# Last layer norm in a VectorE row with uneven roots and a split store, and value products whole where no scores stand beside

## The diff under test

It changes four things.

- In the steps in which no maxima scores are left (step 2 of group 6 and later), the value product is issued whole, after the fourth score, and no longer as two halves after the second and the fourth.
- In the last of the 8 units, `largest`, `inverse_scale` and `scale` follow each other directly on VectorE; the residual and the statistics of tile 3 come behind them.
- The root of ScalarE and the reciprocal of VectorE cover tiles 0 to 5 and tiles 6 and 7, where they covered 0 to 3 and 4 to 7; the last multiply-adds of tiles 4 and 5 are woven between the centring of tiles 6 and 7.
- The store of the second sequence is cut in two, two tiles each.

```diff
+EARLY = NT + 2
...
-            for b in range(B):
-                sp.wait_ge(S[f"ln_y{b}"], NT)
-                sp.dma_start(out_d[b], x4[:, b]).then_inc(stored, 16)
-            sp.wait_ge(stored, 16 * B)
+            sp.wait_ge(S["ln_y0"], NT)
+            sp.dma_start(out_d[0], x4[:, 0]).then_inc(stored, 16)
+            sp.wait_ge(S["ln_y1"], 2)
+            sp.dma_start(out_d[1][:, 0:2, :], x4[:, 1, 0:2]).then_inc(stored, 16)
+            sp.wait_ge(S["ln_y1"], NT)
+            sp.dma_start(out_d[1][:, 2:NT, :], x4[:, 1, 2:NT]).then_inc(stored, 16)
+            sp.wait_ge(stored, 16 * 3)
...
                     tile(g, c, 1)
-                    values(back // NT, back % NT, 0)
+                    if n < 8 * G:
+                        values(back // NT, back % NT, 0)
                     tile(g, c, 2)
...
                     tile(g, c, 3)
-                    values(back // NT, back % NT, 1)
+                    values(back // NT, back % NT, 1 if n < 8 * G else None)
...
-            def layer_norm_root(b):
-                act.wait_ge(S["mv_done"], NT * (b + 1))
-                act.activation(mv[:, b, :, 1], mv[:, b, :, 1], ACT.Sqrt, bias=eps[:, 1:2]).then_inc(S["ln_root"], 1)
+            def layer_norm_root(n, end):
+                act.wait_ge(S["mv_done"], end)
+                variance = mv[:, :, :, :].rearrange("p b t c -> p (b t) c")[:, n:end, 1]
+                act.activation(variance, variance, ACT.Sqrt, bias=eps[:, 1:2]).then_inc(S["ln_root"], 1)
...
-            layer_norm_root(0)
+            layer_norm_root(0, EARLY)
             for t in range(NT):
                 first_scaled(t)
-            layer_norm_root(1)
+            layer_norm_root(EARLY, B * NT)
...
-            def inverse_root(b):
-                dve.wait_ge(S["ln_root"], b + 1)
-                dve.reciprocal(ln_rstd[:, b, :], mv[:, b, :, 1]).then_inc(S["ln_inv"], 1)
-
-            def layer_norm():
-                inverse_root(1)
-                dve.wait_ge(S["ln_inv"], 2)
-                dve.wait_ge(S["ln_w1"], NT)
-                dve.wait_ge(S["shift_ready"], 2)
-                for t in range(NT):
-                    dve.scalar_tensor_tensor(x4[:, 1, t, :], xnorm[:, 1, t, :], ln_rstd[:, 1, t:t + 1], shift[:, 1, :],
-                                             ALU.mult, ALU.add).then_inc(S["ln_y1"], 1)
+            def inverse_root(n, end):
+                dve.wait_ge(S["ln_root"], 1 if n == 0 else 2)
+                dve.reciprocal(ln_rstd[:, :, :].rearrange("p b t -> p (b t)")[:, n:end],
+                               mv[:, :, :, :].rearrange("p b t c -> p (b t) c")[:, n:end, 1]).then_inc(S["ln_inv"], 1)
+
+            def layer_norm(t):
+                dve.wait_ge(S["ln_inv"], 1 if NT + t < EARLY else 2)
+                if t == 0:
+                    dve.wait_ge(S["ln_w1"], 1)
+                    dve.wait_ge(S["shift_ready"], 2)
+                else:
+                    dve.wait_ge(S["ln_w_late"], t)
+                dve.scalar_tensor_tensor(x4[:, 1, t, :], xnorm[:, 1, t, :], ln_rstd[:, 1, t:t + 1], shift[:, 1, :],
+                                         ALU.mult, ALU.add).then_inc(S["ln_y1"], 1)
...
-            for n in range(B * NT):
+            for n in range(B * NT - 1):
...
+            gated_unit(7)
+            largest(7)
+            inverse_scale(7)
+            scale(7)
+            down_residual(3)
             last_quantised_T()
+            statistics(3)
+            mean_and_variance(3)
             down_residual(4)
...
             mean_taken_off(5)
-            inverse_root(0)
+            inverse_root(0, EARLY)
             down_residual(6)
             statistics(6)
             down_residual(7)
...
             mean_taken_off(6)
             mean_and_variance(7)
+            layer_norm(0)
             mean_taken_off(7)
-            layer_norm()
+            layer_norm(1)
+            inverse_root(EARLY, B * NT)
+            layer_norm(2)
+            layer_norm(3)
```

More of the change, by code:

```diff
@@ L208, in build @@
             x1_done x2_done x3_done cond_ready xb_done cols_ready cols_mm root_done rstd_done   o_rinv x2b_done
-            gates_applied out_scaled q_scaled l0_out down_tr down_T_ready newton newton_pool sq_tok amax_done inv_done scale_done deq_done bn_done mv_done ln_root ln_inv  ln_w0 ln_w1 ln_centred""".split()
+            gates_applied out_scaled q_scaled l0_out down_tr down_T_ready newton newton_pool sq_tok amax_done inv_done scale_done deq_done bn_done mv_done ln_root ln_inv  ln_w0 ln_w1 ln_w_late ln_centred""".split()
         S = {n: sem(n) for n in names}
@@ L1600, in mean_taken_off @@
                 dve.scalar_tensor_tensor(xnorm[:, b, t, :], x4[:, b, t, :], mv[:, b, t, 0:1], w_sq[:, :],
-                                         ALU.subtract, ALU.mult).then_inc(S["ln_w1"], 1)
-            def inverse_root(b):
-                dve.wait_ge(S["ln_root"], b + 1)
-                dve.reciprocal(ln_rstd[:, b, :], mv[:, b, :, 1]).then_inc(S["ln_inv"], 1)
-            def layer_norm():
-                inverse_root(1)
-                dve.wait_ge(S["ln_inv"], 2)
-                dve.wait_ge(S["ln_w1"], NT)
-                dve.wait_ge(S["shift_ready"], 2)
-                for t in range(NT):
-                    dve.scalar_tensor_tensor(x4[:, 1, t, :], xnorm[:, 1, t, :], ln_rstd[:, 1, t:t + 1], shift[:, 1, :],
-                                             ALU.mult, ALU.add).then_inc(S["ln_y1"], 1)
+                                         ALU.subtract, ALU.mult).then_inc(S["ln_w_late"], 1)
+            def inverse_root(n, end):
[11 more added lines that the diff above has]
+                                         ALU.mult, ALU.add).then_inc(S["ln_y1"], 1)
             def quantised_down_weights():
```

## What the kernel has to compute

```python
x = x + up                                        # a conditioned bottleneck
x = x + a_alpha * attention(ada_rmsnorm(x, t))    # 16 heads of 8: softmax(scale * q k^T) v
x = x + f_alpha * swiglu(ada_rmsnorm(x, t))
h = x * (scale * rsqrt(mean(x*x) + EPS))
val, gate = split(h @ up_w.T)
h = val * gelu(gate)
s = 127 / clip(max|h|)                            # per token
y = (round(h * s) / s) @ weight_quant(down_w).T + x
out = (y - mean) * rsqrt(var + EPS) * weight + bias
out = (out + tanh(cond @ lin_w.T + lin_b)) * weight + bias
```

## The kernel as it stood

| what | value |
|---|---|
| time, median of 3 runs | 201.97 us |
| the profiled execution's time | 202.0 us |
| its span | 200.1 us |
| TensorE busy | 178.2 us (89%) |
| VectorE busy | 147.9 us (74%) |
| ScalarE busy | 135.4 us (68%) |
| GpSimd busy | 56.9 us (28%) |
| chain that ended last, by engine | TensorE 63%, VectorE 21%, ScalarE 6%, DMA 4% |
| TensorE busy, 127.66 to 137.00 us | 9.34 of 9.34 us, granted clock 1.00 |
| VectorE busy, 190.00 to 197.60 us | 7.04 of 7.60 us |

### Profiler output for the unedited kernel

The page is one execution under the profiler, slowest core; times in us unless marked ns, Lnnn a source line. Parts: engine busy times, 40 slices in busy tenths (PEclk is TensorE's granted clock), DMA queues, the critical chain, the costliest instruction groups (busy, mean ns, idle before and its releaser), DMA issues.

```text
span 200.1 us, 3896 instructions
## 1 busy us (share of the span) xinstructions
PE 178.2 (89%) x1321; PEld 89.6 (45%) x1321; DVE 147.9 (74%) x273; ACT 135.4 (68%) x302; POOL 56.9 (28%) x153
## 2 busy tenths in 40 slices
PE   0699889989999998998989899899999999999940
PEld 0344756544433243543434334364446665744520
DVE  2668535897676999787897999659947733399994
ACT  2030477889778677887878978858763466769891
POOL 8997100076310111111103111105400223011663
PEclk9999999999999999999999999999999999999995
DMA  4999605993998000000000000000000000000002
GB/s 145 355 391 331 225 11 181 272 223 108 291 247 193 16 3 5 0 5 3 2 5 0 2 5 3 2 7 0 3 0 2 0 0 3 0 0 0 2 3 106
DMA packets 7822, 15.76 MB, mean 79 GB/s; under 512 B 1210, under 2 KB 3194, under 8 KB 7546
## 3 DMA queue, kind: packets, MB, share of 16 engines
q1 hardware_dynamic: 7546, 15.37, 25.6%
q0 software_dynamic: 256, 0.13, 0.2%
HBM read 10.68 MB, written 4.72 MB: 77 GB/s over the span
## 4 chain that ended last, share of the span: by engine, by line
PE 63%; DVE 21%; ACT 6%; DMA 4%; issue 4%; SPq 1%; POOL 0%; DVEq 0%; POOLq 0%; ACTq 0%
PE bank L767 12%; DVE maxes L1496 10%; PE bank L737 10%; PE bank L997 7%; PE bank L847 6%; PE bank L725 6%; DMA hyper<-in_L_cond_Wdd 4%; PE bank L544 3%; PE bank L971 3%; DVE hyper L1501 2%; PE bank L748 2%; PE bank L818 2%; PE bank L649 2%; ACT spare L1127 1%; PE bank L627 1%
## 5 line engine op out<-in xcount | busy, mean ns | idle before, releaser
L1496 DVE TENSOR_REDUCE maxes<-bank 128x2 f32<-128x1024 f32 x64 | 77.1, 1223 | 13.3 <-PE bank L725 13.1
L1274 ACT ACTIVATE probs<-bank 128x512 f32<-128x512 f32 x128 | 68.7, 599 | 15.4 <-PE bank L737 12.2
L737 PE MATMUL bank<-Qst,Kst 64*128 64x512 f32 x128 | 43.6, 463 | 0.0
L767 PE MATMUL bank<-probs,Vst 128*32 128x256 f32 (+1 forms) x448 | 39.2, 421 | 3.0 <-DVE hyper L1501 2.9
L725 PE MATMUL bank<-Kst,Qst 64*128 64x512 f32 x128 | 39.9, 453 | 1.0 <-DVE maxes L1496 1.0
L737 PEld LDWEIGHTS bank<-Qst,Kst 64*128 64x128 f32 x128 | 18.7, 184 | 22.7 <-ACT probs L1274 14.4
L414 POOL CAST max_split<-maxes 128x8 fp32r<-128x8 f32 x16 | 3.0, 189 | 61.0 <-DVE maxes L1496 61.0
L725 PEld LDWEIGHTS bank<-Kst,Qst 64*128 64x128 f32 x128 | 15.9, 184 | 6.9 <-DVE maxes L1496 5.2
L767 PEld LDWEIGHTS bank<-probs,Vst 128*32 128x32 f32 x448 | 9.0, 107 | 20.5 <-ACT probs L1274 13.3
L422 POOL COPY Vst<-spare 128x36 f32<-128x36 f32 x32 | 6.6, 219 | 31.8 <-PE bank L767 31.8
L997 PE MATMUL bank<-up_T,hT 128*128 128x512 f32 x32 | 14.9, 599 | 0.0
(11 more groups left out here) (203 smaller groups left out, 273.0 us busy)
## 6 DMA issues: line engine op xcount, KB each, us to landing
hyper<-in_L_cond_Wdd SPq DMA_DIRECT2D x4, 512.0 KB, 6.1
hyper<-in_L_cond_Wdu SPq DMA_DIRECT2D x4, 512.0 KB, 8.5
kept_rows<-Qst SPq DMA_DIRECT2D x8, 256.0 KB, 3.7
kept_rows<-hyper SPq DMA_DIRECT2D x8, 256.0 KB, 3.2
Qst<-kept_rows SPq DMA_DIRECT2D x2, 512.0 KB, 8.8
Kst<-kept_rows SPq DMA_DIRECT2D x2, 512.0 KB, 9.5
Qst<-kept_rows SPq DMA_DIRECT2D x2, 320.0 KB, 5.3
Kst<-kept_rows SPq DMA_DIRECT2D x2, 320.0 KB, 6.9
```

Source lines behind the costliest of these rows:

```text
L737: pe.matmul(ring_bank(key), Kst[at:at + SEP, pair, c * P:(c + 1) * P], Qst[at:at + SEP, pair, :], start=True, stop=True).then_inc(S["ring_ ...
L767: mm = pe.matmul(OT_BANK[VW * j:VW * (j + 1), at:end], Vst[:, c, j, :], probs[:, c % 2, j, at:end], start=c == 0 and half != 1, stop=c == ...
L1274: act.activation(probs[:, c % 2, j, :], ring_bank(("e", g, c, j)), ACT.Exp, scale=ATTN_SCALE).then_inc(S["ring_done"], 1)
L1496: dve.tensor_reduce(maxes[:, pair % 2, :, t], S_BUF[n % 2][:, :].rearrange("p (q k) -> p q k", k=L), AX_X, ALU.max).then_inc(S["s_maxed"], 1)
```

## A guess before measuring

The prediction took TensorE to bound the attention. From 201.97 us, 1.5 us more for the attention and 0.3 us less for the tail gave 203.2 us, range 202.1 to 204.0.

## Timing with the edit

New time over old: 1.0093, so slower.

The changed kernel takes 203.55 us, the median of 6 runs (203.47 to 203.71); the kernel before took 201.98 us beside it. The ratio is 1.0093, with a 95% interval of 1.0079 to 1.0107: slower by 1.6 us. The profiled execution took 203.47 us with a span of 201.7 us, where the one before had 200.1 us.

The account below looks back on a forecast made before the run.

Parts of the forecast that it names:

- A half product filled a wait: Last six attention steps: the first half product fills TensorE's wait for the fourth score's bank; moved, roughly 0.3 us idle.
- A step is 0.42 us longer: Last six attention steps: a whole product of 0.99 us follows the fourth score, where a half of 0.57 us was left.
- Where the step's saving comes from: Last six attention steps: one whole value product was claimed to be 0.15 us cheaper than two halves.
- Three steps ahead of the group 6 copy, +1.26 us: Attention: three longer steps precede the group 6 output copy that starts VectorE's chain, delaying it 1.26 us.
- Attention 1.3 to 1.6 us later: Attention's end: TensorE 2.5 us late, less a 0.33 us wait and back-to-back transposes; 1.3 to 1.6 us later, nothing absorbs it.
- The last quantisation gains nothing: Tail: the last quantisation stands behind ScalarE's 1.28 us table load, not VectorE, so VectorE's reordering saves little.
- Filling gaps and weaving in the final adds saves 0.15 us: Tail: filling gaps between the last operations saves perhaps 0.15 us before the final adds, which took 1.14 us.
- The feared queue of issues: Last store: three issues of 0.68 us each queue on one engine, giving back most of a few tenths saved in transfer.
- Tail in all: Everything after the last feed-forward tile: reordering, filled gaps and smaller last store together were to give -0.3 us.

## Afterwards

### Why the prediction was right

The main cause of the measured outcome is the place of the value products in the last six attention steps. With this part alone the kernel took 203.70 us, ratio 1.0090 (1.0064 to 1.0115), against 1.0093 for the full change; with the rest of the change alone it took 201.75 us, ratio 1.0000.

The prediction was 203.2 us, from 1.5 us more for the attention and 0.3 us less for the tail; the kernel took 203.55 us. Its mechanism held, but both terms were off in the same direction, so they did not cancel: by the traces the attention lost 1.86 us and not 1.5, and the tail gained about 0.1 us and not 0.3.

**A half product filled a wait: held.** The prediction was that the fourth score of a step has to wait for the bank that the step's first exponential frees, and that the first half product stands in that hole. Before, the profile shows no idle time ahead of these scores; after, 2.3 us in six waits on ScalarE, 0.25 to 0.45 us each. The half product did not fill the hole to its end: in the step looked at, about 0.18 us of wait was left, inside the 0.61 us of the third and fourth score. Putting the same whole products behind the second score, into the hole, gave 200.59 us, ratio 0.9937 (0.9917 to 0.9958): nothing but the place separates 200.6 from 203.7 us. The Trainium skill (TensorE: Matmul & The Clock Gate, Step-by-step: what each phase is for) says that only weight loads are pulled ahead while matmuls stay in program order. The trace agrees: the product, whose inputs were ready, never passed the waiting score.

**A step is 0.42 us longer: held.** It went from 2.18 to 2.61 us, 0.43 us.

**Where the step's saving comes from: wrong reason, right sum.** The prediction held one whole product to be 0.15 us cheaper than two halves. With both halves moved behind the fourth score, they took 1.00 us back to back, and the whole one 0.99 us; that kernel took 203.84 us, like the one with whole products (203.70 us). What costs 0.14 us is having scores between the two halves, which makes TensorE change from value products to scores and back once more, and not the number or width of the pieces. The step's sum was unharmed, since the change removes that change-over as well. The Trainium skill (TensorEngine Tiling (Array Packing), Key Properties) says that a change of tiling mode drains the engine. The trace is in line with it: scores use tiles of 64 rows by 128 columns and value products 128 by 32. That it is the drain was not tested.

**Three steps ahead of the group 6 copy, +1.26 us: held.** The copy on VectorE started at 138.02 us and not 136.94; with the 0.19 us by which this execution was early at the start of the stretch, that is +1.27 us.

**Attention 1.3 to 1.6 us later: sized too low.** The stretch to the gate product grew from 21.60 to 23.46 us, 1.86 us. TensorE's own delay and not VectorE's ended it: VectorE started normalising for the last transposes only 1.07 us later (146.27 against 145.20 us) and was done at 147.14 us, before TensorE reached them at 147.55 us. Up to the wait ahead of those transposes the steps put 2.53 us on TensorE. The change took back that wait, 0.33 us, and another 0.33 us in the transposes, which had kept the pace of VectorE's normalisations (0.92 us) and now ran back to back (0.59 us): 2.53 - 0.33 - 0.33 = 1.87 us. The prediction named just these terms, 2.5 us less 0.33 us less what back to back would give, but its total of 1.3 to 1.6 us needs 0.6 to 0.9 us from the transposes. That is the term that was mis-sized. Nothing behind absorbed it, as forecast: from the gate product to the end the span has 52.57 us, before 52.64.

**The last quantisation gains nothing: held.** It starts 1.41 us after ScalarE's table load begins in both kernels, though VectorE's scale comes earlier. But what was pushed behind it on VectorE, the residual and statistics of tile 3, now delays tile 5: the aggregation of its statistics starts 2.96 us after the table load begins, before 2.50. The root, which now also waits for tile 5, starts 3.18 us after it, before 3.10, and the residual of tile 7 4.19 us after it, before 4.09.

**Filling gaps and weaving in the final adds saves 0.15 us: wrong.** From the table load to the last add the tail is 0.20 us longer. The residual of tile 7 has 0.10 us of that already, ahead of the first woven add; the rest comes behind it. There the first two of the woven instructions took 0.45 and 0.54 us, while GpSimd did its own adds (196.60 to 198.39 us), and the next, after GpSimd had ended, 0.34 us. Before, the final adds began when GpSimd was nearly done (at 196.48 of 196.60 us). But one multiply-add before the change took 0.35 us (from 195.94 us) though GpSimd was adding then too, so how much GpSimd accounts for is not shown.

**The store: gain right, price wrong.** With half the bytes in the last store the way from the last add to the end of the span went from 2.48 to 2.19 us. The feared queue of issues does not exist: a merged row of 1.36 us for two issues had been read as 0.68 us each, but it spans the gap between them; each takes 0.33 to 0.42 us and the last starts 0.03 us after the last add. Tail in all: 0.20 - 0.29, about -0.1 us where -0.3 was forecast. In time the tail alone gave no measurable difference.

The sum 1.5 - 0.3 = 1.2 us thus stands against 1.6 us measured. The spans of the two profiled executions agree with that: 1.86 - 0.1 us, less the 0.19 us by which the changed one was early at the start of the stretch.

### What to carry to other kernels

On an engine that keeps its program order, a piece of work is worth what it hides: before merging two pieces into a cheaper one, look at what the instruction behind each of them waits for. If merging pays, put the merged piece where the longer wait is. Here the same merge is worth +1.9 us behind the fourth score and -1.2 us behind the second. Read the busy time of a merged timeline row over its gaps only after checking that it has none.

### What the runs showed of the hardware

- Value products for 4 heads over 256 columns, standing alone between scores of another tile shape, take 0.57 us in the chain; two such sets back to back take 1.00 us, as one set over 512 columns does (0.99 us). Standing apart thus costs 0.14 us, and it adds two changes between scores and value products: by this estimate about 0.07 us a change, at a granted clock of 1.00. What in a change takes the time was not isolated.
- VectorE's fused multiply-add over 128x128 with both tensors in SBUF took 0.34 to 0.35 us alone; while GpSimd added tensors in SBUF, three in the kernel after took 0.45 to 0.54 us, and of two in the kernel before one took 0.45 and one 0.35 us. The Trainium skill (SBUF — State Buffer, Who interferes with whom) says that a VectorE instruction with two SBUF inputs contends with a GpSimd one that reads SBUF. The trace agrees in direction for four of the five, with 0.1 to 0.2 us each, and shows nothing of it in the fifth.
